# Feed-forward stage: turning integer activations by word blocks through DRAM in place of TensorE

## The diff under test

The three turns of the second stage leave TensorE. ScalarE's int8 result is stored to DRAM, read back so that partition 32q + t holds, for each of four groups of 32 tokens, token t of the group and column block q; VectorE then transposes blocks of 32x32, as 32-bit words of four int8 each for the integers and as bf16 for ATG. A cast with a stride of four bytes takes the words apart into bf16 tiles. The order of features that results is met by permuting the rows of W1, W2, Wo and the rms weight on the host. VectorE and ScalarE make two of the four casts each. The stores and loads are issued by SyncE.

```diff
@@ sp
+        def blocks(scratch, r, w, j):
+            return scratch[r * C:(r + 1) * C, j * w:(j + 1) * w].rearrange("(g t) w -> t g w", g=4)
         for c in range(NCH + 1):
+            b = c - 1
+            if b >= 0:
+                for q in range(4):
+                    e.wait_ge(s_hqi, 4 * b + q + 1)
+                    e.dma_start(out=sHQ[b * C:(b + 1) * C, q * 1024:(q + 1) * 1024],
+                                in_=HQI[:, q * 1024:(q + 1) * 1024]).then_inc(d_hw[q], 16)
+                if b:
+                    e.wait_ge(s_hqt, b)
+                for q in range(4):
+                    e.wait_ge(d_hw[q], 16 * (b + 1))
+                    e.dma_start(out=HQS8[32 * q:32 * q + 32, :].rearrange("t (g w) -> t g w", g=4),
+                                in_=blocks(sHQ, b, 1024, q)).then_inc(d_hr, 16)
+            if c + 1 < NCH:
+                e.wait_ge(s_xq, c + 2)
+                e.dma_start(out=sXQ[(c + 1) * C:(c + 2) * C, :], in_=XQI[:]).then_inc(d_xw, 16)
+            if b >= 1:
+                store_y(b - 1)
+            if c + 2 < NCH:
+                load_xb(c + 2)
...
+                    e.dma_start(out=XQS8[32 * q:32 * q + 32, :].rearrange("t (g w) -> t g w", g=4),
+                                in_=blocks(sXQ, c + 1, 256, q)).then_inc(d_xr, 16)
+            if b >= 0:
+                e.wait_ge(s_atg, b + 1)
+                e.dma_start(out=sATG[b * C:(b + 1) * C, :], in_=ATG[:]).then_inc(d_aw, 16)
             if c + 1 < NCH:
                 load_b(c + 1)
...
+                    e.dma_start(out=ATS[32 * q:32 * q + 32, :].rearrange("t (g w) -> t g w", g=4),
+                                in_=blocks(sATG, b, 256, q)).then_inc(d_ar, 16)
@@ pe
-                if b >= 0:
-                    turn_quarter(b, q)
...
                 quarter(b, 0)
-                e.wait_ge(s_atg, b + 1)
-                e.wait_ge(s_hqfd, 2 * b + 2)
-                turn(PYT[0], ATG, 8, s_t)
                 quarter(b, 1)
-                if c + 1 < NCH:
-                    turn_rows(c + 1)
                 quarter(b, 2)
@@ dve
+        def turned_h(b):
+            e.wait_ge(d_hr, 64 * (b + 1))
+            if b:
+                e.wait_ge(s_hqfd, 2 * b)
+                e.wait_ge(s_hqfa, 2 * b)
+            e.transpose(out=HQT[:].rearrange("p (k g j) -> p g k j", k=8, g=4),
+                        in_=HQS[:].rearrange("p (g k i) -> p g k i", g=4, k=8)).then_inc(s_hqt, 1)
         def cast(b, q):
...
+            e.tensor_copy(out=HQF[:, q * 8:(q + 1) * 8, :].rearrange("p (k f) t -> p k f t", k=2),
+                          in_=HQT8[:, q * 1024:(q + 1) * 1024].rearrange(
+                              "p (k t f) -> p k f t", k=2, f=4)).then_inc(s_hqfd, 1)
+        def turned_x(c):
...
+            e.transpose(out=XQT[:].rearrange("p (k g j) -> p g k j", k=2, g=4),
+                        in_=XQS[:].rearrange("p (g k i) -> p g k i", g=4, k=2)).then_inc(s_xqt, 1)
...
+            e.tensor_copy(out=XNT[c % 2][:].rearrange("p (k f) t -> p k f t", k=2),
+                          in_=XQT8.rearrange("p (k t f) -> p k f t", k=2, f=4)).then_inc(s_xnt, 1)
+        def turned_att(b):
+            e.wait_ge(d_ar, 64 * (b + 1))
...
+            e.transpose(out=ATGF[:].rearrange("p k (g j) -> p g k j", g=4),
+                        in_=ATS[:].rearrange("p (g k i) -> p g k i", g=4, k=8)).then_inc(s_atgf, 1)
# order of VectorE's calls in one round, - before, + after
- cast(b,0) cast(b,1) bias(c,0) cast(b,2) evacuate(b,0) cast(b,3) bias(c,1) largest(c,0)
- gate(b) bias(c,2) evacuate(b,2) largest(c,1) bias(c,3) largest(c,2) power(c) largest(c,3)
- scales(c) evacuate_att(b) rows(c+1) top(c+2) residual(b) turned(c+2) finish(b)
+ bias(c,0) turned_h(b) cast(b,0) bias(c,1) largest(c,0) cast(b,2)
+ gate(b) bias(c,2) largest(c,1) bias(c,3) largest(c,2) power(c) largest(c,3)
+ turned_att(b) scales(c) turned_x(c+1) top(c+2) residual(b) finish(b)
@@ act
-        def evacuate(b, q):
+        def cast(b, q):
...
+            e.copy(out=HQF[:, q * 8:(q + 1) * 8, :].rearrange("p (k f) t -> p k f t", k=2),
+                   in_=HQT8[:, q * 1024:(q + 1) * 1024].rearrange(
+                       "p (k t f) -> p k f t", k=2, f=4)).then_inc(s_hqfa, 1)
```

More of the change, by code:

```diff
@@ L12 @@
 I8 = mybir.dt.int8
+I32 = mybir.dt.int32
 F8 = mybir.dt.float8e4
@@ L48, in build_program @@
     dDtb = nc.dram_tensor("dt_bias", [1, H], F32, kind="ExternalInput").ap()
-    dRms = nc.dram_tensor("rms_w", [D, 1], F32, kind="ExternalInput").ap()
+    dRms = nc.dram_tensor("rms_w", [128, 2], F32, kind="ExternalInput").ap()
     dW1t = nc.dram_tensor("w1t", [E, FF], F32, kind="ExternalInput").ap()
@@ L66, in build_program @@
     sWo = nc.dram_tensor("scr_wo", [E, E], BF16).ap()
+    sXQ = nc.dram_tensor("scr_xq", [T, E], I8).ap()
+    sHQ = nc.dram_tensor("scr_hq", [T, FF], I8).ap()
+    sATG = nc.dram_tensor("scr_atg", [T, E], BF16).ap()
     es = contextlib.ExitStack()
@@ L89, in build_program @@
     COL = {n: sb("c_" + n, [128, 1])
-           for n in ("swc1", "swc1i", "swc2", "swc2i", "wtot", "rmsh")}
+           for n in ("swc1", "swc1i", "swc2", "swc2i", "wtot")}
+    RMSH = sb("RMSH", [128, 2])
     WQ = sbA("WQ", [128, 8192], BF16)
@@ L108, in build_program @@
     DTBB = sbA("DTBB", [128, 16])
-    RMSC = sbA("RMSC", [128, 1])
+    RMSC = sbA("RMSC", [128, 2])
     C1E5 = sbA("C1E5", [128, 1])
@@ L166, in build_program @@
     WO = sbB("WO", [128, 8192], BF16)
-    HQI = [sbB("HQI%d" % i, [128, FF], I8) for i in range(2)]
-    HQB = sbB("HQB", [128, FF], BF16)
+    HQI = sbB("HQI", [128, FF], I8)
+    HQS = sbB("HQS", [128, FF // 4], I32)
+    HQT = sbB("HQT", [128, FF // 4], I32)
+    XQS = sbB("XQS", [128, E // 4], I32)
+    XQT = sbB("XQT", [128, E // 4], I32)
+    ATS = sbB("ATS", [128, E], BF16)
     HQF = sbB("HQF", [128, 32, 128], BF16)
@@ L237, in build_program @@
     d_atb, d_gbb, d_y = (sem2("d_" + n) for n in ("atb", "gbb", "y"))
-    s_t = sem("s_t")
+    d_xw, d_xr, d_hr, d_aw, d_ar = (sem("d_xw"), sem("d_xr"), sem("d_hr"), sem("d_aw"),
+                                    sem("d_ar"))
+    d_hw = [sem("d_hw%d" % i) for i in range(4)]
+    s_xqt, s_hqt = sem("s_xqt"), sem("s_hqt")
     s_hqfd = sem("s_hqfd")
@@ L250, in build_program @@
     s_hqi = sem("s_hqi")
-    s_hqb = sem("s_hqb")
     s_asq, s_ae, s_ar, s_rr, s_atn = (sem("s_asq"), sem("s_ae"), sem("s_ar"),
@@ L282, in build_program @@
               (DTBB[:], dDtb.broadcast_to([128, 16])),
-              (RMSC[0:64, :], dRms), (RMSC[64:128, :], dRms)]
+              (RMSC[:], dRms)]
     for t in range(3):
@@ L297, in build_program @@
     PTT = PT[:].bitcast(BF16)[:, 256:512]
-    PYT = [PYW[:].bitcast(BF16)[:, i * 1024:(i + 1) * 1024] for i in range(2)]
+    HQS8, HQT8 = HQS[:].bitcast(I8), HQT[:].bitcast(I8)
+    XQS8, XQT8 = XQS[:].bitcast(I8), XQT[:].bitcast(I8)
     RD2 = RD[:].rearrange("p h i -> p (h i)")
@@ L394, in sp, with store_y @@
                         in_=sWo[i * 128:(i + 1) * 128, :]).then_inc(d_wo, 16)
-        for c in range(NCH + 1):
+        def blocks(scratch, r, w, j):
+            return scratch[r * C:(r + 1) * C, j * w:(j + 1) * w].rearrange("(g t) w -> t g w", g=4)
+        def store_y(b):
+            e.wait_ge(s_yout, b + 1)
+            e.dma_start(out=dy[b * C:(b + 1) * C, :], in_=YOUT[b % 2][:]).then_inc(d_y[b % 2], 16)
+        for c in range(NCH + 1):
+            b = c - 1
[17 more added lines that the diff above has]
+                load_xb(c + 2)
+            if c + 1 < NCH:
+                e.wait_ge(d_xw, 16 * (c + 1))
+                if c:
+                    e.wait_ge(s_xqt, c)
+                for q in range(4):
+                    e.dma_start(out=XQS8[32 * q:32 * q + 32, :].rearrange("t (g w) -> t g w", g=4),
[3 more added lines that the diff above has]
+                e.dma_start(out=sATG[b * C:(b + 1) * C, :], in_=ATG[:]).then_inc(d_aw, 16)
@@ L396, in sp @@
             if c + 1 < NCH:
                 load_b(c + 1)
[L398 to L403, removed]
+            if b >= 0:
+                e.wait_ge(d_aw, 16 * (b + 1))
+                if b:
+                    e.wait_ge(s_atgf, b)
+                for q in range(4):
+                    e.dma_start(out=ATS[32 * q:32 * q + 32, :].rearrange("t (g w) -> t g w", g=4),
+                                in_=blocks(sATG, b, 256, q)).then_inc(d_ar, 16)
@@ L404, in sp @@
+        store_y(NCH - 1)
         e.wait_ge(d_y[0], 16 * (NCH // 2))
@@ L695, in pe @@
         e.nop().then_inc(s_enda["pe"], 1)
-        e.wait_ge(s_xqb, 1)
+        e.wait_ge(s_xqb, 8)
         e.wait_ge(s_e, 2 * NCH - 1)
@@ L715, in hidden @@
             m.then_inc(s_ph, 1)
[L718 to L732, removed]
         def quarter(b, q):
@@ L756, in pe @@
                     e.wait_ge(s_enda[n], 1)
-                turn_rows(1)
             else:
@@ L770, in pe @@
                     e.wait_ge(d_wo, 16 * 8)
+                else:
+                    e.wait_ge(s_res, b)
                 e.wait_ge(s_atgf, b + 1)
```

(104 more changed lines are left out.)

## The program it belongs to

```python
xn = layernorm(x)
# gated linear attention with decay, 16 heads of 64
att = rmsnorm(causal(q @ k.T * decay) @ v) * rms_w
attn = (att * silu(xn @ Wg)) @ Wo
# feed-forward with 8-bit activations and ternary weights
def bitlinear(x, w, b):
    xn = rmsnorm(x)
    xq = round(xn * s) / s        # s = 127 / max|xn| of the token
    wq = ternary(w)
    return xq @ wq.T + b
ffn = bitlinear(gelu(bitlinear(xn, w1, b1)), w2, b2)     # 1024 -> 4096 -> 1024
y = x + attn + ffn
```

## Where the time went without the edit

| | us |
|---|---|
| median of 3 runs | 1870.09 (1869.6 to 1870.33) |
| profiled execution, own time | 1870.39 |
| its span on the slowest core | 1868.8 (other cores from 1859.0) |
| busy over the span: PE, DVE, ACT, POOL | 1748.4, 1378.8, 1111.2, 583.2 |
| stretch 1300 to 1368 us (two rounds, 384 matmuls): PE, DVE, ACT, POOL busy | 67.63, 51.23, 41.02, 12.81 |
| same stretch: granted clock, DMA share, GB/s | 1.00, 0.14, 47 |
| one HG<-PH (L1052), one HMX<-HG (L1059), one AM<-ASQ (L1087), DVE | 1.27, 1.21, 1.21 |
| GT then ATG (L1098, L1104), DVE | 1.23 + 0.69 |
| idle of PE from 785 to 1853 us before the turns of HQB | 9.7 |

### Profiler output for the unedited kernel

How to read it: one execution, slowest core, us unless ns; L and a number is a source line. 1 busy time by engine, 2 the same in 40 slices (tenths; PEclk the granted TensorE clock), 3 DMA queues, 4 the chain that set the end, 5 groups by cost and what they waited for, 6 DMA issues and landing times.

```text
span 1868.8 us, 43439 instructions; the slowest of 8 cores (1859.0 to 1868.8 us)
## 1 busy us (share of the span) xinstructions
PE 1748.4 (94%) x14636; PEld 1031.6 (55%) x14636; DVE 1378.8 (74%) x2322; ACT 1111.2 (59%) x1589; POOL 583.2 (31%) x317
## 2 busy tenths in 40 slices
PE   2699999999999996699999999999999999999998
PEld 2468777767876773344444444444444444444444
DVE  5477789986777986667767777777777687677774
ACT  2556665666666664665665656656656656656553
POOL 3245555555555553121121121121211211211210
PEclk9899999999999997899999999999999999999999
DMA  9678656666765665101111111111111111111000
GB/s 296 185 237 235 171 166 175 158 165 170 183 175 149 175 166 182 62 35 46 58 35 46 57 35 51 52 46 47 44 46 58 35 46 57 35 46 57 35 35 23
DMA packets 93736, 190.34 MB, mean 102 GB/s; under 512 B 40912, under 2 KB 40944, under 8 KB 93392
## 3 DMA queue, kind: packets, MB, share of 16 engines
q1 hardware_dynamic: 92976, 187.23, 34.3%
q0 software_dynamic: 544, 0.35, 0.2%
HBM read 143.38 MB, written 35.65 MB: 96 GB/s over the span
## 4 chain that ended last, share of the span: by engine, by line
PE 69%; DVE 11%; issue 8%; ACT 5%; SPq 3%; DMA 2%; DVEq 1%; ACTq 0%
PE PY L739 18%; PE PH L713 16%; PE PA L513 6%; PE PA L523 5%; PE PYW L778 5%; PE PC L513 4%; PE PB L523 4%; PE PYW L530 4%; DVE HG L1052 3%; SPq L321 3%; DVE HMX L1059 2%; ACT HQI L1384 1%; DMA W2Q<-Wg 1%; DVE HQB L1067 1%; PE PC L543 1%
## 5 line engine op out<-in xcount | busy, mean ns | idle before, releaser
L713 PE MATMUL PH<-W1Q,XNT 128*128 128x512 fp8e4 x2048 | 468.0, 382 | 10.8 <-DVE XNT L820 10.8
L739 PE MATMUL PY<-W2Q,HQF 128*128 128x512 fp8e4 x2048 | 463.0, 379 | 0.0
L713 PEld LDWEIGHTS PH<-W1Q,XNT 128*128 128x128 bf16 x2048 | 197.6, 98 | 234.8 <-issue 18.6
L739 PEld LDWEIGHTS PY<-W2Q,HQF 128*128 128x128 bf16 x2048 | 196.5, 98 | 219.8 <-issue 0.5
L494 POOL TENSOR_TENSOR ATN<-ATBB,RR 128x1024 bf16<-128x1024 bf16 x32 | 60.8, 1901 | 634.7 <-DVE RR L1120 634.7
L1052 DVE SCALAR_TENSOR_TENSOR HG<-PH,A1ALL,B1BC 128x1024 f32<-128x1024 f32 x128 | 163.0, 1273 | 11.2 <-PE PH L713 11.2
L1369 ACT ACT_TABLE_LOAD x32 | 41.1, 1283 | 218.4 <-DVE HG L1052 218.4
L1384 ACT ACTIVATE HQI<-HG,QS 128x1024 int8<-128x1024 f32 x128 | 136.6, 1137 | 46.3 <-DVE QS L1129 46.3
L506 POOL TENSOR_TENSOR XB<-X,B2BC 128x1024 f32<-128x1024 f32 x32 | 84.4, 2636 | 248.9 <-DVE YOUT L1147 248.9
L1369 ACT ACTIVATE HG<-HG 128x1024 f32<-128x1024 f32 x128 | 134.8, 1053 | 35.7 <-DVE HG L1052 35.3
L1059 DVE TENSOR_REDUCE HMX<-HG 128x1 f32<-128x1024 f32 x128 | 154.8, 1209 | 0.3 <-issue 0.3
(11 more groups left out here) (191 smaller groups left out, 2902.9 us busy)
## 6 DMA issues: line engine op xcount, KB each, us to landing
X<-x SPq DMA_DIRECT2D x64, 512.0 KB, 4.9
WST<-w1t SPq DMA_DIRECT2D x64, 512.0 KB, 5.0
WST<-w2t SPq DMA_DIRECT2D x64, 512.0 KB, 4.2
y<-YOUT SPq DMA_DIRECT2D x32, 512.0 KB, 2.6
scr_g<-GO SPq DMA_DIRECT2D x32, 256.0 KB, 3.2
QZ<-QT SPq DMA_DIRECT2D x64, 128.0 KB, 5.8
scr_att<-GO SPq DMA_DIRECT2D x32, 256.0 KB, 4.5
GBB<-scr_g SPq DMA_DIRECT2D x32, 256.0 KB, 2.6
```

The costliest lines, as they stand in the source:

```text
L713: m = e.matmul(PH[pr % 2][:, ns * 512:(ns + 1) * 512], XNT[c % 2][:, kt, :], W1Q[:, lo:lo + 512], start=(kt == 0), stop=(kt == 7))
L739: m = e.matmul(PY[:, ns * 512:(ns + 1) * 512], HQF[:, kt, :], W2Q[:, kt * E + ns * 512: kt * E + (ns + 1) * 512], start=(kt == 0), stop=(k ...
```

## Timing with the edit

| | before | after |
|---|---|---|
| median, us | 1870.21 (4 runs) | 1766.42 (4 runs, 1764.55 to 1766.8) |
| profiled span, slowest core, us | 1868.8 | 1764.9 |
| PE, DVE, ACT busy, us | 1748.4, 1378.8, 1111.2 | 1651.5, 1305.2, 1110.5 |
| a round of the second stage, mean of 30, us | 34.36 | 31.08 |

The account below looks back on a forecast made before the run. TensorE was taken to bound the second stage, with the ring through DRAM level with its floor: 2.6 us less a round times 31 is 81 us, the last round gives back 4, so 1870 - 81 + 4 = 1793 us, range 1772 to 1832.

Parts of the forecast that it names:

- The round after: Second stage: a round of the changed kernel put at 31.4 us, 2.6 us less, times 31 is 81 us.
- TensorE's floor: Second stage: nine groups of 16 wide matmuls at 3.45 us each hold TensorE 31.05 us a round.
- Six turns make 2.7 us: Second stage before the change: six groups of eight TensorE turns, 0.45 us each, take 2.7 us a round.
- A round is 34.0 us, with 0.25 us of gaps: Second stage before the change: 31.05 us of wide groups, 2.7 us of turns and 0.25 us of gaps.
- 31 rounds can give back at most 91 us: Second stage: upper bound on the gain from taking away the turns and most of the gaps.
- The ring is level with the floor: Second stage: VectorE's list, ScalarE's quantisations, store, load and issuing take 30.6 us, level with TensorE's 31.05 us.
- The last round gives about 4 us back: Last round: no W1 work hides the trip to DRAM, so about 4 us of the gain is lost.
- VectorE becomes about 23.6 us a round: Second stage: VectorE loses about 8 us, gains about 6 us; its 25.6 us a round become 23.6 us.
- The way to slower: Ring: transposes and casts at twice the estimate, transfers landing in 4 us; ring over 35 us, kernel 1910 us; slower: 0.09.

## Afterwards

### Why the prediction was right in direction and too small

The main cause of the outcome is TensorE's own time. The second stage is bound by it before and after; the 48 turns a round held it for 2.67 us, and the waits they brought with them for 0.6 us. Putting only the turns back into the changed kernel, with a constant to turn and nobody to read them, took it from 31.08 to 33.76 us a round and to 1850.7 us. Leaving only VectorE's four casts a round out of the kernel before gave 33.77 us a round and 1849.5 us (on the chip of both runs the kernel before took 1874.2 us). So of 98.4 us in 30 rounds about 80 are the turns and 18 the waits.

The forecast was 77 us of gain, the measured gain 103.8. Two terms of the round failed. The round before had been put at 34.0 us and took 34.36 us, which is 10.8 us over 30 rounds. The round after had been put at 31.4 us, since the trip through DRAM was held to be level with TensorE's floor; it took 31.08 us, which is 9.6 us, because that path is over 2 us shorter than a round and hides behind TensorE altogether. The rest of the miss lies outside the 30 rounds: 5.5 us in round 1 and 3.2 us at the end, less 1.85 us before round 1. Step by step:

- "TensorE is the limit, and the floor of a round is nine wide groups, 31.05 us": right. After the change it is 31.08 us, with TensorE busy for 932.00 of 932 us.
- "Six turns make 2.7 us": right, 2.68 us a round with the turns put back alone.
- "A round is 34.0 us, with 0.25 us of gaps": wrong. Over 30 rounds it was 34.36 us with 0.6 us of gaps. I took a window of 68 us for two rounds because its busy time nearly filled it; starts of the same group 30 rounds apart give the period. A window's busy share does not. This made "31 rounds can give back at most 91 us" too low; the 30 rounds alone gave 98.4.
- "The ring is level with the floor": wrong. The ring is the path from the transpose of one chunk's integers through VectorE's list, ScalarE's quantisation, and the store and load, to the transpose of the next. The sum for it was 30.6 us, and 28.8 us were measured: from the transpose of HQS to the first quantisation 19.1 us (1304.61 to 1323.74) where the sum had 20.5, quantisation 4.3 us as predicted, and 5.4 us where stores, loads and issuing had 5.8 (with one landing added, the integers are done at 1310.77 us and the loads have landed by 1316.20 us). The largest single term was the cast with a stride: 0.69 us, not 1.2, twice. The 1.2 us came from the mean of the old casts, 1,200 ns, which mixes three casts of 0.68 us a round with one of 2.84 us beside GpSimd. Lengthening the trip by one landing of 2.86 us cost only 0.64 us a round; a second one cost 2.5 us more. So the ring has 2.2 to 2.4 us to spare, and the 0.3 us a round that the prediction charged for it does not exist.
- "The last round gives about 4 us back": the wait is there, the size was off. TensorE waits 5.0 us for the trip through DRAM at the end, and its next 48 matmuls take 13.47 us where 10.52 is usual, at a lower granted clock. But the kernel before spent 6.1 us there between two W2 products (1839.85 to 1845.97 us), on waits and turns, so the part of the span behind the 30 rounds is only 0.8 us longer.
- Left out of the sum: round 1, 8.1 us shorter, where one mean round (2.6 us) had been counted. The kernel before waited 4.35 us there for the first cast, and TensorE's next group took 5.30 us where 3.62 is usual, with a granted clock of 0.70 from 777.5 to 783.2 us; with VectorE's four casts left out, 5.0 us of it came back. Against it stand 1.85 us more before round 1, where the x integers make their first trip.
- "VectorE becomes about 23.6 us a round": right, 23.4 us over 30 rounds (701 us).
- "The way to slower costs 1910 us": not reached, and too cheap by its own terms. 5 us for slower transposes and casts and 2.8 us for two slower landings make the ring 38.4 us, 4.4 us over the 34.0 us taken for a round, and with it the kernel about 2010 us.

The feared way to slower is real but far: it took two more landings, about 5.5 us, on the trip to eat up the gain (1876.9 us against 1874.2 for the kernel before on that chip).

### What to carry to other kernels

When one engine is full, the worth of a helper that runs on it is its own time plus the waits it brings; moving it even to a longer path pays as long as that path closes inside a round. Sum that path with each operation's own duration, and measure slack by lengthening it on purpose: where growth begins, the slack ended. Take a period from starts many rounds apart, not from a window that looks full.

### What the runs showed of the hardware

VectorE transposes 32x32 blocks of 32-bit words as fast as of bf16: 1,235 ns for 1,024 elements a partition in both types, so four int8 go in the time of one. The Trainium skill ("Vector Engine (DVE) Microarchitecture Reference", "The reshape front-end and per-opcode configuration") has one element per cycle per lane for it. Here it was 1.2 ns an element, start and end included; no row shows VectorE's clock, so the runs neither confirm nor contradict the page.

The cast of int8 with a stride of four bytes to bf16 took 688 ns for 1,024 elements. The same form into XNT took 1,189 ns on average and 876 ns at the least; it ran while GpSimd was at work on ATN (the cast from 1324.17 us, GpSimd from 1322.96 to 1324.86 us), and no run here had it alone, so that the port is the reason is likely but not shown.

After an idle stretch TensorE can come back at half its clock. With two landings added to the trip, a group of 16 wide matmuls took its usual 3.61 us after 3.23 us of idling, and 5.30 us after 3.91 us, with a granted clock of 0.76 from 1233 to 1240 us. The length of the wait alone does not settle it: another group took 5.30 us after only 2.30 us.

```profile
1233.98 5.30 PE L772 MATMUL PH<-W1Q,XNT 128*128 128x512 fp8e4 x16 [3.91 <-DVE HG L1085]
...
1270.14 3.61 PE L772 MATMUL PH<-W1Q,XNT 128*128 128x512 fp8e4 x16 [3.23 <-DVE HG L1085]
...
1510.41 5.30 PE L772 MATMUL PH<-W1Q,XNT 128*128 128x512 fp8e4 x16 [2.30 <-DVE HG L1085]
```

In the changed kernel's last round, after 4.99 us of idling, the granted clock was 0.50 (1.2 GHz) from 1739.9 to 1745.8 us, which cost 2.95 us on top of the wait (13.47 us for 48 matmuls against 10.52).
